# Output projection of a transformer layer: 24 matmuls of 256 columns regrouped as 8 of 512 and 8 of 256

### What does this kernel compute?

```python
o = jnp.einsum('bhnm,bhmd->bhnd', attn, v)
o = o.transpose(0, 2, 1, 3).reshape(b, n, H * HD)      # H * HD = 1024
x = x + o @ Wout.T                                     # the output projection
tok = x.reshape(-1, d)                                 # d = 256
gate = jax.nn.softmax(tok @ Wgate.T, axis=-1)          # 8 experts
```

### What was edited?

High and low projection weights lie side by side in one tile. One matmul of 512 columns multiplies a high chunk of `o` by both; its high-by-low half gets a half bank of its own. The low chunk of `o` takes a matmul of 256 columns as before. VectorE adds the two halves and the residual in two dependent operations. The logits move to the first columns of the bank.

```diff
-        wo_hi = a("wo_hi", [P, PAIRS, D], F32R)
-        wo_lo = a("wo_lo", [P, PAIRS, D], F32R)
+        wo_both = a("wo_both", [P, PAIRS, 2, D], F32R)
...
-        logit = op_bank[:, D:D + E]
+        logit = op_bank[:, 0:E]
...
-                    nc.vector.tensor_tensor(tok[:, r, :], op_bank[:, 0:D], xr[:, r, :], ALU.add).then_inc(tok_done, 1)
+                    nc.vector.tensor_tensor(tok[:, r, :], op_bank[:, D:2 * D], xr[:, r, :], ALU.add).then_inc(side_done, 1)
+                    dve.wait_ge(side_done, t + 1)
+                    nc.vector.tensor_tensor(tok[:, r, :], op_bank[:, 0:D], tok[:, r, :], ALU.add).then_inc(tok_done, 1)
...
-                    n = 0
                     for c in range(PAIRS):
-                        for oo, ww in ((o_hi, wo_hi), (o_hi, wo_lo), (o_lo, wo_hi)):
-                            last = nc.tensor.matmul(op_bank[:, 0:D], oo[:, r, c, :], ww[:, c, :],
-                                                    start=n == 0, stop=n == 3 * PAIRS - 1)
-                            n += 1
+                        both = wo_both[:, c, :, :].rearrange("p h d -> p (h d)")
+                        if c:
+                            nc.tensor.matmul(op_bank[:, 0:D], o_lo[:, r, c, :], wo_both[:, c, 0, :],
+                                             start=False, stop=False)
+                        last = nc.tensor.matmul(op_bank[:], o_hi[:, r, c, :], both,
+                                                start=c == 0, stop=c == PAIRS - 1)
+                        if not c:
+                            nc.tensor.matmul(op_bank[:, 0:D], o_lo[:, r, c, :], wo_both[:, c, 0, :],
+                                             start=False, stop=False)
                     last.then_inc(op_full, 1)
```

More of the change, by code:

```diff
@@ L200, in stage_a @@
             sem(n) for n in ("tok_summed", "tok_meaned", "tok_squared", "row_done"))
-        op_full, tok_done, gt_full, tokT_done, gate_full, gmax_done, gexp_done, ginv_done, gate_done = (
-            sem(n) for n in ("op_full", "tok_done", "gt_full", "tokT_done", "gate_full", "gmax_done",
+        op_full, side_done, tok_done, gt_full, tokT_done, gate_full, gmax_done, gexp_done, ginv_done, gate_done = (
+            sem(n) for n in ("op_full", "side_done", "tok_done", "gt_full", "tokT_done", "gate_full", "gmax_done",
                              "gexp_done", "ginv_done", "gate_done"))
@@ L571, in low_weights @@
                     nc.vector.tensor_tensor(
-                        wo_lo[:, cut, :], w_raw[n].rearrange("p (k c) -> p k c", c=D),
-                        wo_hi[:, cut, :].bitcast(F32), ALU.subtract).then_inc(wvo_lod, 1)
+                        wo_both[:, cut, 1, :], w_raw[n].rearrange("p (k c) -> p k c", c=D),
+                        wo_both[:, cut, 0, :].bitcast(F32), ALU.subtract).then_inc(wvo_lod, 1)
             ln_sums(0, 0)
@@ L622, in high_weights @@
                     cut = slice((n - NW) * PAIRS // NO, (n - NW + 1) * PAIRS // NO)
-                    nc.scalar.copy(wo_hi[:, cut, :], w_raw[n].rearrange("p (k c) -> p k c", c=D)).then_inc(w_hid, 1)
+                    nc.scalar.copy(wo_both[:, cut, 0, :], w_raw[n].rearrange("p (k c) -> p k c", c=D)).then_inc(w_hid, 1)
             ln_square(0, 0)
```

### Where does the old version spend its time?

One profiled execution on the slowest core, in us unless ns is written; L12 is line 12 of the kernel. 1 busy time (PEld: TensorE's weight loads), 2 busy tenths in 40 slices (PEclk: granted clock), 3 DMA queues, 4 the chain that ended last, 5 costly groups with the idle time before them and its releaser, 6 DMA issues. The chain is left out here.

```text
span 1698.1 us, 49338 instructions
## 1 busy us (share of the span) xinstructions
PE 1584.7 (93%) x17136; PEld 1373.3 (81%) x17136; DVE 1348.9 (79%) x2854; ACT 1063.8 (63%) x2219; POOL 963.3 (57%) x1601
## 2 busy tenths in 40 slices
PE   4999999999999999999999999975549999999998
PEld 3788888888888888888888888865438888888897
DVE  7988988888988989898898888863967567676753
ACT  3777777777777767777777777762006553466453
POOL 5856565655556565655556565542136666766673
PEclk9999999999999999999999999996559999999999
DMA  4001010101101010101101010001202343433332
GB/s 145 20 14 37 27 39 28 39 27 31 35 27 40 27 40 26 40 27 33 33 27 40 27 39 24 21 30 52 79 26 82 70 86 65 95 84 67 55 76 25
DMA packets 56728, 76.75 MB, mean 45 GB/s; under 512 B 8160, under 2 KB 50400, under 8 KB 54496
## 3 DMA queue, kind: packets, MB, share of 16 engines
q1 hardware_dynamic: 44256, 56.92, 10.3%
q0 software_dynamic: 12288, 17.05, 6.3%
HBM read 48.51 MB, written 25.43 MB: 44 GB/s over the span
## 5 line engine op out<-in xcount | busy, mean ns | idle before, releaser
L337 POOL TENSOR_TENSOR prob<-prob,p_inv 128x512 f32<-128x512 f32 x128 | 135.2, 1057 | 395.4 <-DVE p_inv L495 395.4
L769 PE MATMUL bank<-w_hi,h_hi 128*128 128x512 f32 x768 | 330.9, 431 | 6.9 <-POOL w_lo L297 3.2
L769 PE MATMUL bank<-w_lo,h_hi 128*128 128x512 f32 x768 | 306.0, 398 | 0.0
L769 PE MATMUL bank<-w_hi,h_lo 128*128 128x512 f32 x768 | 305.3, 398 | 0.0
L349 POOL TENSOR_TENSOR raw<-raw,rstd 128x512 f32<-128x512 f32 x256 | 262.3, 1056 | 5.0
L666 ACT COPY pT<-bank 64x256 f32<-64x256 f32 x512 | 187.6, 367 | 48.4 <-PE bank L822 42.2
L647 ACT ACTIVATE sq<-raw 128x512 f32<-128x512 f32 x256 | 160.8, 628 | 42.9 <-DVE ss L466 26.1
L458 DVE COPY raw<-bank 128x512 f32<-128x512 f32 x256 | 175.1, 686 | 11.9 <-PE bank L769 9.6
L769 PEld LDWEIGHTS bank<-w_hi,h_hi 128*128 128x128 f32 x768 | 146.0, 190 | 39.3 <-POOL w_lo L297 3.6
L769 PEld LDWEIGHTS bank<-w_hi,h_lo 128*128 128x128 f32 x768 | 145.7, 190 | 34.8
L466 DVE TENSOR_REDUCE ss<-sq 128x8 f32<-128x512 f32 x256 | 166.5, 671 | 0.3 <-ACT sq L647 0.3
(11 more groups left out here) (150 smaller groups left out, 4329.1 us busy)
## 6 DMA issues: line engine op xcount, KB each, us to landing
tokx<-row SPq DMA_DIRECT2D x64, 132.0 KB, 1.8
xs<-in_x SPq DMA_DIRECT2D x64, 128.0 KB, 2.1
xr<-in_x SPq DMA_DIRECT2D x64, 128.0 KB, 2.2
out_x<-tok SPq DMA_DIRECT2D x64, 128.0 KB, 2.0
f_raw<-in_fc1T SPq DMA_DIRECT2D x8, 1024.0 KB
f_raw<-in_fc2T SPq DMA_DIRECT2D x8, 1024.0 KB, 4.9
raw<-in_wqkvT SPq DMA_DIRECT2D x4, 512.0 KB, 5.3
v_sb<-in_wqkvT SPq DMA_DIRECT2D x2, 512.0 KB, 7.3
```

The lines of the kernel that those rows point to most:

```text
L337: nc.gpsimd.tensor_tensor(part, part, p_inv[:, half, :].unsqueeze(2).broadcast_to((P, HB, SEQ)), ALU.mult).then_inc(prob_done, 1)
L769: last = nc.tensor.matmul(qkv_bank[b % 3][:], hh[:, r, k, :], ww[:, k, cut], start=n == 0, stop=n == 3 * KD - 1)
```

### What were the times without the change?

| What | Value |
| --- | --- |
| Time, median of 3 runs (lowest to highest) | 1697.81 us (1697.37 to 1700.48) |
| The profiled execution's own time | 1700.06 us |
| Its span | 1698.1 us |
| Busy TensorE, VectorE, ScalarE, GpSimd (share of the span) | 93%, 79%, 63%, 57% |
| A step of stage A, 600.00 to 617.70 us | 17.70 us, TensorE busy 17.55, VectorE busy 15.79 |
| Granted TensorE clock in that step | 1.00 of full speed |
| The end of stage A, 1120.00 to 1180.00 us | 60.00 us, TensorE busy 39.10, VectorE busy 25.64 |

### What was expected?

The prediction took TensorE to bound the steady part of stage A. Saving 3.5 us and losing 2 us gave -1.5 us, or 1696.3 us; better hiding of weight loads made it 1695.8 us, range 1692.3 to 1699.3.

### Faster or slower?

Run time went up by 0.79%.

The changed kernel takes 1712.44 us (median of 4 runs, 1710.25 to 1713.53), the kernel before 1698.55 us beside it: 13.9 us more, a ratio of 1.0079 with a 95% interval of 1.0062 to 1.0097. It is slower, by just under 1%.

What follows compares the result with a forecast made beforehand.

Steps and rivals of the forecast that it cites:

- In the steady part this is hidden.: Steady part of stage A: VectorE's second add (0.45 us) fits its idle time, about 1 us per tile; token needed 1.4 us later.
- The prediction's rival: Steady part: VectorE's later PSUM copies hold TensorE back 0.1 us more than it gains per step; near 1703 us; slower: 0.10.
- The matmuls' saving: Stage A projection on TensorE: 2.88 us per tile becomes 2.82, saving about 0.06 us, some 3.5 us over 64 tiles.
- without a gap: Steady part of stage A: TensorE's matmuls follow one another densely, busy for 17.55 us in a step of 17.70 us.
- gives back about 2 us: End of stage A: the second add is not hidden; five weight-load waits of 0.45 us each cost about 2 us.

### Why was the prediction wrong?

The prediction was 1695.8 us, nearly unchanged; the measured time is 1712.44 us against 1698.55 us before. The main cause: VectorE's second, dependent add stands ahead of `hf` (the normalised input, which VectorE reads out of a PSUM bank) in VectorE's order of work, so TensorE's transposes of the probabilities, which reuse that bank, start 0.557 us after the matmul ahead of them instead of 0.234 us, on average over the steps. The whole change with two small VectorE operations moved from ahead of `hf` to behind it took 1692.22 us, with that distance back at 0.235 us; the same move in the kernel before changed nothing (1696.38 against 1697.16 us). With the old matmuls and the add merely made twice the kernel took 1714.46 us.

Point by point:

- **"In the steady part this is hidden."** This step failed. The prediction compared the added 0.45 us with VectorE's idle time of about 1 us ahead of the add. But that idle time lies before the add: VectorE can't start it until the projection is done, so nothing behind it can be made up out of that wait. What counts is how much later than the add each of its followers may come. The prediction looked at one follower, `tok` itself, which has 1.4 us. Another, `hf`, has far less. In the kernel before it ended at 617.91 us in one step, and its bank was wanted at 618.23; two steps later it ended at 652.72 and was wanted at 652.82. That is 0.32 and 0.10 us of room, less than the 0.46 us by which the second add delays all that follows. These times stood in the trace before. After the change VectorE still sat idle for 0.89 us ahead of its first add while TensorE waited for VectorE later in the same step. The Trainium skill, in "PSUM — Partial Sum Buffer", section "Engine vs sequencer instructions", states that VectorE's queue is strictly first in, first out; the trace agrees, as `hf` starts behind the sums that it doesn't need (in the changed kernel at 606.81 us, after 0.41, 0.15, 0.42 and 0.16 us of them).
- **The size of the wait.** One step is a poor guide to it: the 0.32 us above lay in a step in which TensorE was itself held up by 0.30 us more than usual behind the projection (last point but one). With the regrouped matmuls and a single add (the high-by-low half left out) these hold-ups are gone, and `hf` ended 0.06, 0.31, 0.10 and 0.33 us ahead of the transposes in the four steps of the loop's body. Transposes that wait start 0.05 to 0.06 us after `hf` ends, so about 0.14 us of room can be used on average. An estimate from these numbers is 0.46 - 0.14 = 0.32 us of new waiting per step. Measured are 0.557 us with both adds against 0.239 us with the single one: 0.318 us.
- **The prediction's rival came close.** It had VectorE with too little slack, so that its later copies out of PSUM hold TensorE back by 0.1 us more than it gains in each step, and put the end at 1703 us. The operation that held TensorE back was not one of the copies but `hf`, and the wait was 0.323 us per step.
- **The matmuls' saving, 0.06 us per tile or 3.5 us, was undersized.** The regrouped matmuls with one add took 1691.1 us against 1697.16 us: 6.1 us. The dense part is as forecast: from the first projection matmul to the next qkv matmul 2.96 us became 2.91 us, 64 x 0.05 = 3.2 us. But the prediction's "without a gap" was misread: the step of 17.70 us that it took for typical holds a gap, with 0.42 us from the last projection matmul to the next qkv matmul, where 0.12 is usual, and most steps take 17.29 to 17.31 us. In the kernel before twelve of the loop's steps have such a gap, all on the grid of every fourth step: nine of 0.31 to 0.62 us and three of 0.17 to 0.21 us, together 3.2 us above the usual. With the regrouped matmuls none is left.
- **At the end of stage A, "gives back about 2 us".** TensorE's waits ahead of the last five transposes of `tok` grew as forecast, from 0.52, 1.61, 2.37, 2.36 and 0.52 us to 0.98, 1.79, 2.82, 2.82 and 0.98 us, 2.0 us in all. But the stretch from the first of these waits to the start of stage B only went from 60.4 to 61.0 us. The rest of it shrank by 1.4 us, at a mean granted clock of 0.79 after and 0.77 before; why the clock differed is not shown.

The two profiled executions spanned 1698.1 and 1708.2 us, so what their traces hold must add up to 10.1 us, and not to the 13.9 us between the medians (the execution profiled before, 1700.06 us, was long for its kernel; the one after, 1710.25 us, was the shortest of four). From the first projection to the 54th, 921.3 us became 935.4 us, 14.1 us more: the distance to the transposes gave +18.2, the eight transposes themselves +2.8 (behind a wait they take 1.02 instead of 0.97 us), the projection with the gap behind it -5.9, and the qkv matmuls -1.0. Outside this stretch the trace after is 4.0 us shorter. Of these, 3.1 lie where the loop ends: there the trace before has one wait of 1.89 us for `hf` that the trace after doesn't have; what made it is not shown.

### What carries over to other kernels?

Idle time that an engine spends waiting for the very operation that grows is no slack for it. To add work to an in-order engine, follow the operations behind it to the point where another engine wants their result or the buffer they free, and take the smallest room found over all the steps of the loop's body, not the engine's idle total and not the room of one step. Where the room is too small, move work that nobody needs soon behind the urgent operation: here 0.57 us of sums, moved, turned a loss of 14 us into a gain of 5.

### What did the runs show of the hardware that was not expected?

The kernels with 24 matmuls per projection load more instructions than those with 16. The row of the instruction queue (packets, MB, share) of the kernel before, and then of the changed one:

```profile
q8 instruction: 156, 2.56, 0.7%
```

```profile
q8 instruction: 46, 0.75, 0.2%
```

The kernel before with its sums moved and the one with the add made twice also show 156 packets; the regrouped matmuls with one add and with the sums moved show 46. One of the gaps in the kernel before, between two steps, is the 0.42 us from the start of the last projection matmul at 614.48 us to that of the next qkv matmul:

```profile
614.90 0.49 PE L769 MATMUL bank<-w_hi,h_hi 128*128 128x512 f32 x1
```

Such gaps come only some 69.7 us apart or multiples of it (266.5, 336.1, 405.9 us and on), which is four steps, the body of the loop. They occur in the three kernels with 156 packets and in none of the three with 46 while the loop runs. The instruction queue's row for 200 to 1000 us alone, well inside the loop, is this in the kernel before:

```profile
q8 instruction: 103, 1.69, 0.9%
```

That is about 9 packets for each of the 11.5 turns of the loop in that time. In the changed kernel the same view has no row of this queue: from 200 to 1000 us it moved nothing. So the loop fetches instructions in every turn before, and none after.

The Trainium skill, in "Runtime: NRT & Kernel Launch", section "Instruction fetch mechanics", states that TensorE holds 128 KiB of instructions (2048), refilled in blocks of 16 KiB (256 instructions), and that a taken branch whose target isn't in the current window of two pages must first fetch it. The trace agrees in the size of a packet (2.56 MB / 156 = 16 KB). It differs on the window: a turn of the changed kernel's loop has some 1700 matmuls and weight loads (851 and 850 from 550.00 to 620.60 us), an estimate of more than six such blocks by that page's figure, and yet no fetch followed its branch.

That it is TensorE's instructions which q8 brings, and that fetching them opens the gaps, is argued from these counts; no run changed the number of TensorE's instructions alone, so it is not shown.
